# Two layer norms and two rounding passes moved from VectorE to ScalarE in a decoder block kernel

**Profiler page.** The page is one execution under the profiler, slowest core; times in us unless marked ns, Lnnn a source line. Parts: engine busy times, 40 slices in busy tenths (PEclk is TensorE's granted clock), DMA queues, the critical chain, the costliest instruction groups (busy, mean ns, idle before and its releaser), DMA issues.

```text
span 1043.1 us, 12507 instructions
## 1 busy us (share of the span) xinstructions
PE 628.5 (60%) x4290; PEld 468.9 (45%) x4298; DVE 806.0 (77%) x1274; ACT 669.8 (64%) x929; POOL 148.0 (14%) x151
## 2 busy tenths in 40 slices
PE   0304352152625778967887896888679877686600
PEld 0203242142514665755665565566557644454400
DVE  0834878979887799999989999999899988443155
ACT  7776836368424667957776785877678666474432
POOL 1100000010000103112210311121031023121211
PEclk9956676576865899989998998999899988797955
DMA  8600514001000200020002002000100200205035
GB/s 355 270 0 1 200 62 161 1 0 40 22 0 1 81 1 1 2 101 1 1 27 75 2 0 101 0 0 11 71 0 0 82 0 1 81 1 201 21 128 194
DMA packets 18398, 59.88 MB, mean 57 GB/s; under 512 B 1712, under 2 KB 1712, under 8 KB 15280
## 3 DMA queue, kind: packets, MB, share of 16 engines
q1 hardware_dynamic: 18352, 59.29, 15.3%
HBM read 46.70 MB, written 12.58 MB: 57 GB/s over the span
## 4 chain that ended last, share of the span: by engine, by line
DVE 34%; PE 25%; issue 19%; ACT 17%; POOL 2%; DMA 2%; DVEq 0%; SPq 0%; ACTq 0%; POOLq 0%
PE big L1352 8%; PE pair L1510 5%; PE hid L1498 5%; ACT work L533 3%; DVE work L1046 3%; DVE work L1052 3%; DVE work L994 2%; DVE work L1059 2%; DVE sm L1071 2%; DVE sm L974 1%; PE two L1462 1%; DVE work L882 1%; PE two L1432 1%; DMA work<-y_dram 1%; ACT work L596 1%
## 5 line engine op out<-in xcount | busy, mean ns | idle before, releaser
L1498 PE MATMUL hid<-work,w_late 128*128 128x256 f16 x1024 | 139.6, 296 | 28.4 <-ACT work L704 26.0
L1498 PEld LDWEIGHTS hid<-work,w_late 128*128 128x128 f16 x1024 | 107.2, 106 | 57.0 <-ACT work L704 31.4
L1510 PE MATMUL pair<-w_late,work 128*128 128x512 f16 x512 | 123.3, 387 | 9.0 <-POOL work L459 8.8
L1352 PE MATMUL big<-work,w_x 128*128 128x256 bf16 x1024 | 123.4, 281 | 5.1 <-DVE work L994 5.1
L1352 PEld LDWEIGHTS big<-work,w_x 128*128 128x128 fp8e4 x1024 | 103.4, 101 | 20.2 <-issue 5.6
L459 POOL TENSOR_TENSOR work<-work 128x512 f16<-128x512 f32 x64 | 86.5, 1352 | 166.0 <-ACT work L714 166.0
L994 DVE TENSOR_TENSOR work<-big,work 128x512 f32<-128x512 f32 x96 | 62.6, 682 | 23.0 <-PE big L1352 22.2
L1510 PEld LDWEIGHTS pair<-w_late,work 128*128 128x128 f16 x512 | 50.7, 100 | 62.4 <-POOL work L459 11.4
L704 ACT ACTIVATE work<-hid,pk,sc 128x256 f32<-128x256 f32 x128 | 65.3, 556 | 12.5 <-PE hid L1498 6.4
L712 ACT ACTIVATE work<-work,sc 128x512 f32<-128x512 f32 x64 | 46.2, 723 | 35.8 <-PE pair L1510 33.9
L464 POOL TENSOR_SCALAR sm<-sm 128x2 f32<-128x2 f32 x16 | 7.7, 484 | 428.7 <-DVE sm L1084 428.7
(11 more groups left out here) (183 smaller groups left out, 1503.0 us busy)
## 6 DMA issues: line engine op xcount, KB each, us to landing
work<-x SPq DMA_DIRECT2D x16, 512.0 KB, 5.4
work<-w SPq DMA_DIRECT2D x8, 1024.0 KB, 4.7
work<-wx SPq DMA_DIRECT2D x7, 1024.0 KB, 23.9
w_late<-wdt SPq DMA_DIRECT2D x4, 1024.0 KB, 13.8
work<-ctxt SPq DMA_DIRECT2D x8, 512.0 KB, 4.1
x_dram<-work SPq DMA_DIRECT2D x8, 512.0 KB, 3.2
y_dram<-work SPq DMA_DIRECT2D x16, 256.0 KB, 2.0
work<-x_dram SPq DMA_DIRECT2D x8, 512.0 KB, 5.8
```

The costliest lines, as they stand in the source:

```text
L1352: last = t.matmul(big[use % NB][:, j], w[:, k, n0 + j * P:n0 + (j + 1) * P], rhs[:, k], start=(k == 0), stop=(k == kn - 1))
L1498: last = t.matmul(hid[i][:], w1v[:, k, m * P:(m + 1) * P], part_[:, k], start=(k == 0 and n == 0), stop=(k == KD - 1 and n == 1))
L1510: last = t.matmul(pair[i][:], part_[:, o, i * P:(i + 1) * P], w2v[:, m], start=(m == 0 and n == 0), stop=(m == KH - 1 and n == 1))
```

**Old kernel.**

- median of 3 runs: 1047.35 us (1045.24 to 1050.54)
- profiled execution: its own time: 1044.89 us
- profiled execution: span: 1043.1 us
- TensorE (PE) matmul: 628.5 us busy, 60%
- VectorE (DVE): 806.0 us busy, 77%
- ScalarE (ACT): 669.8 us busy, 64%
- GpSimd (POOL): 148.0 us busy, 14%

**Computes.**

```python
def bitlinear(x, W, act_bits=8):
    ws = jnp.mean(jnp.abs(W)) + EPS
    Wq = jnp.clip(jnp.round(W / ws), -1.0, 1.0) * ws
    s = Qb / jnp.clip(jnp.max(jnp.abs(x), axis=-1, keepdims=True), EPS, None)
    xq = jnp.clip(jnp.round(x * s), -Qb - 1.0, Qb) / s
    return jnp.einsum('btd,od->bto', xq, Wq)

def attn(x):                                   # inner = 1024
    xc = depthwise_conv1d(bitlinear(rmsnorm(x, norm_w), input_proj_w), conv_w, conv_b, 2)[:, :T]
    dt = jnp.clip(jax.nn.softplus(bitlinear(xc, dt_proj_w)), 0.001, 1.0)
    b_t, c_t = split(jnp.clip(bitlinear(xc, x_proj_w), -5.0, 5.0))
    alpha = jnp.exp(jnp.clip(dt * -softplus(A_log), -10.0, 0.0))
    prefix = jnp.cumprod(alpha, axis=1)
    hseq = prefix * jnp.cumsum(dt * b_t / shifted(prefix), axis=1)
    return x + bitlinear(silu(nan_to_num(hseq * jnp.tanh(c_t))), out_proj_w)

def ffn(x):                                    # hidden = 2048, ternary W1 and W2
    return fp4_activation(gelu(x @ W1.T + b1) @ W2.T + b2)   # one scale for the whole tensor

x = _layernorm(x + attn(x))
x = _layernorm(x + wkv(k=x, v=ctx))            # recurrence over the tokens
x = _layernorm(x + ffn(x))
```

**Patch.** Both inner layer norms become ScalarE activations of the form x * scale + bias, with the inverse root as scale and minus mean times inverse root as bias; GpSimd makes this bias with two more small operations for each norm. The two rounding passes of the input x become ScalarE activations too, the adding of 1.5 * 2^23 as bias with the token's scale, the subtracting as bias. The steps stand at new places in ScalarE's list, and `x_quantised`, of which VectorE keeps only the small operations that make the scale, stands earlier in VectorE's list.

```diff
--- before.py
+++ after.py
@@ -177,7 +177,7 @@
         hscale, a1_scale, a2_scale, b1_max = col("hscale"), col("a1s"), col("a2s"), col("b1m")
         y_max = col("y_max", TT)
 
-        sm = sb("sm", [P, 64])
+        sm = sb("sm", [P, 68])
         ss, mx, rst, rx1, sr, m2, r2, s2, rw, tmp = (sm[:, 2 * n:2 * n + 2] for n in range(10))
         m3, r3, s3 = (sm[:, 58 + 2 * n:60 + 2 * n] for n in range(3))
         bn1 = sm[:, 20:32].rearrange("p (t s) -> p t s", t=TT)
@@ -187,6 +187,7 @@
         mv2 = sm[:, 50:54].rearrange("p (t s) -> p t s", t=TT)
         rs2 = sm[:, 54:56]
         ym = sm[:, 56:58]
+        nm1, nm2 = sm[:, 64:66], sm[:, 66:68]
 
 
         big = [ps(f"big{i}", [P, 2, T]) for i in range(NB)]
@@ -229,7 +230,7 @@
         m3_done = sig("m3_done", 4 * TT)
         yf_done, yq_done = sig("yf_done", TT), sig("yq_done", TT)
         st1_done, ag1_done = sig("st1_done", 2), sig("ag1_done", 2)
-        v1_done, rs1_done, x1_done = sig("v1_done"), sig("rs1_done"), sig("x1_done", 2)
+        v1_done, rs1_done, x1_done = sig("v1_done", 2), sig("rs1_done", 2), sig("x1_done", 2)
 
 
         v_in = sig("v_in", 16)
@@ -240,7 +241,7 @@
         num_done, den_done = sig("num_done", KD), sig("den_done", KD)
         ln_done, rd_done, q_done, y0_done = sig("ln_done"), sig("rd_done"), sig("q_done"), sig("y0_done")
         t2_done, st2_done, ag2_done = sig("t2_done", 2), sig("st2_done", 2), sig("ag2_done", 2)
-        v2_done, rs2_done, x2_done = sig("v2_done"), sig("rs2_done"), sig("x2_done", 2)
+        v2_done, rs2_done, x2_done = sig("v2_done", 2), sig("rs2_done", 2), sig("x2_done", 2)
         x2_out = sig("x2_out", 16)
         hi_done, lo_done = sig("hi_done"), sig("lo_done")
         hid_full, gelu_done = sig("hid_full", KH), sig("gelu_done", KH)
@@ -458,18 +459,22 @@
                 o = slice(2 * (q % 2), 2 * (q % 2) + 2)
                 g.tensor_tensor(hl[:, o], h[:, o], hh[:, o], ALU.subtract).then_inc(hl_done.sem, 1)
 
-            def rsqrt(b, ready, mv, rs, mid, done, eps):
+            def rsqrt(b, ready, mv, rs, nm, mid, done, eps):
 
                 wait_apart(pool, pool_held, ready, b)
                 g.tensor_scalar(rs, mv[:, :, 1], 1.0, eps, ALU.mult, ALU.add).then_inc(mid.sem, 1)
-                wait(pool, mid, b)
+                g.tensor_scalar(nm, mv[:, :, 0], -1.0, 0.0, ALU.mult, ALU.add).then_inc(mid.sem, 1)
+                wait(pool, mid, b, 1)
                 g.tensor_tensor(rs, rs, cst[:, 2:4], ALU.pow).then_inc(done.sem, 1)
+                wait(pool, mid, b, 2)
+                wait(pool, done, b, 1)
+                g.tensor_tensor(nm, nm, rs, ALU.mult).then_inc(done.sem, 1)
 
             def mixer_rsqrt(b):
-                rsqrt(b, ag1_done, mv1, rs1, v1_done, rs1_done, EPS / 4)
+                rsqrt(b, ag1_done, mv1, rs1, nm1, v1_done, rs1_done, EPS / 4)
 
             def mixed_rsqrt(b):
-                rsqrt(b, ag2_done, mv2, rs2, v2_done, rs2_done, EPS)
+                rsqrt(b, ag2_done, mv2, rs2, nm2, v2_done, rs2_done, EPS)
 
             def prologue():
                 b1_maximum()
@@ -585,6 +590,27 @@
                 wait(act, big_read, b - 1, 4)
                 s.activation(area["r1"], two[:, D:D + T], ACT.Identity, scale=ws["in"]).then_inc(r1_done.sem, 1)
 
+            def x_rounded(b):
+
+                wait(act, xs_done, b)
+                for i in range(TT):
+                    s.activation(xw[:, i], xw[:, i], ACT.Identity, scale=sr[:, i:i + 1], bias=rnd[:, 0:1]).then_inc(xf_done.sem, 1)
+                wait(act, xf_done, b)
+                wait(act, onx_full, b - 1)
+                s.activation(xi, xw, ACT.Identity, bias=rnd[:, 1:2]).then_inc(xi_done.sem, 1)
+
+            def mixer_norm(b):
+                wait(act, rs1_done, b)
+                wait(act, x2_out, b - 1)
+                wait(act, w_full, b - 1, 3)
+                for i in range(TT):
+                    s.activation(x1[:, i], xr[:, i], ACT.Identity, scale=rs1[:, i:i + 1], bias=nm1[:, i:i + 1]).then_inc(x1_done.sem, 1)
+
+            def mixed_norm(b):
+                wait(act, rs2_done, b)
+                for i in range(TT):
+                    s.activation(x1[:, i], x1[:, i], ACT.Identity, scale=rs2[:, i:i + 1], bias=nm2[:, i:i + 1]).then_inc(x2_done.sem, 1)
+
             def conv_tap(b, half):
 
                 for m in range(4 * half, 4 * half + 4):
@@ -720,6 +746,7 @@
                 weight("in", range(count["in"]))
                 x_squares(0)
                 weight("dt", range(count["dt"]))
+                x_rounded(0)
                 x_transposed(0)
                 conv_tap(0, 0)
                 conv_tap(0, 1)
@@ -737,6 +764,7 @@
                 alpha(0, 0)
                 softplus(0, 1)
                 alpha(0, 1)
+                x_rounded(1)
                 x_transposed(1)
                 sum_abs(0, 0)
                 weight_counted("w1")
@@ -758,6 +786,7 @@
                 x_squares(2)
                 alpha(1, 1)
                 y_rounded(0, 0)
+                x_rounded(2)
                 y_rounded(0, 1)
                 y_channels(0, 0)
                 y_channels(0, 1)
@@ -767,6 +796,7 @@
                 tanh(1)
                 conv_tap(2, 0)
                 conv_tap(2, 1)
+                mixer_norm(0)
                 keys(0)
                 silu(1, 0)
                 silu(1, 1)
@@ -783,10 +813,12 @@
                 at(x_squares, b + 2)
                 at(softplus_log, b + 1, 0)
                 at(softplus_log, b + 1, 1)
+                at(mixed_norm, b - 1)
                 at(alpha, b + 1, 0)
                 at(y_rounded, b, 0)
                 at(x2_high, b - 1)
                 at(alpha, b + 1, 1)
+                at(x_rounded, b + 2)
                 at(y_rounded, b, 1)
                 at(y_channels, b, 0)
                 at(x_transposed, b + 2)
@@ -797,6 +829,7 @@
                 at(conv_tap, b + 2, 0)
                 at(conv_tap, b + 2, 1)
                 at(tanh, b + 1)
+                at(mixer_norm, b)
                 at(gelu, b - 1, 1)
                 at(gelu, b - 1, 2)
                 at(keys, b)
@@ -938,12 +971,6 @@
                 t.reciprocal(sr, rx1).then_inc(xs_done.sem, 1)
                 wait(dve, xs_done, b, 3)
                 t.tensor_tensor(sr, sr, rst, ALU.mult).then_inc(xs_done.sem, 1)
-                wait(dve, xs_done, b, 4)
-                for i in range(TT):
-                    t.tensor_scalar(xw[:, i], xw[:, i], sr[:, i:i + 1], ROUND, ALU.mult, ALU.add).then_inc(xf_done.sem, 1)
-                wait(dve, xf_done, b)
-                wait(dve, onx_full, b - 1)
-                t.tensor_scalar(xi, xw, ROUND, None, ALU.subtract).then_inc(xi_done.sem, 1)
 
             def projected(b):
 
@@ -1094,14 +1121,6 @@
                         .then_inc(out_read.sem, 1)
                 statistics(b, xr, bn1, mv1, (out_read, 0), st1_done, ag1_done)
 
-            def mixer_norm(b):
-                wait(dve, rs1_done, b)
-                wait(dve, x2_out, b - 1)
-                wait(dve, w_full, b - 1, 3)
-                for i in range(TT):
-                    t.tensor_scalar(x1[:, i], xr[:, i], mv1[:, i, 0:1], rs1[:, i:i + 1], ALU.subtract, ALU.mult)\
-                        .then_inc(x1_done.sem, 1)
-
             def wkv_below(b):
                 wait(dve, ekv_done, b)
                 for m in range(KD):
@@ -1131,12 +1150,6 @@
                         wait(dve, x1_done, b)
                     t.tensor_tensor(x1[:, i], x1[:, i], two[:, i * D:(i + 1) * D], ALU.add).then_inc(t2_done.sem, 1)
                 statistics(b, x1, bn2, mv2, (t2_done, 0), st2_done, ag2_done)
-
-            def mixed_norm(b):
-                wait(dve, rs2_done, b)
-                for i in range(TT):
-                    t.tensor_scalar(x1[:, i], x1[:, i], mv2[:, i, 0:1], rs2[:, i:i + 1], ALU.subtract, ALU.mult)\
-                        .then_inc(x2_done.sem, 1)
 
             def x2_low(b):
 
@@ -1232,7 +1245,6 @@
                 state(1, 1)
                 mixer_out(0)
                 conv(2, 0)
-                mixer_norm(0)
                 conv(2, 1)
                 conv_scales(2, 0)
                 values(0)
@@ -1247,15 +1259,14 @@
                 at(product_out, b + 1, B_OUT, 0)
                 at(mixed, b - 1)
                 at(product_out, b + 1, B_OUT, 1)
-                at(mixed_norm, b - 1)
                 at(y_scales, b, 0)
                 at(x_maximum, b + 2)
+                at(x_quantised, b + 2)
                 at(ffn_out, b - 2)
                 at(x2_low, b - 1)
                 at(decay, b + 1, 0)
                 at(dt_b, b + 1, 0)
                 at(y_scales, b, 1)
-                at(x_quantised, b + 2)
                 at(recurrence, b + 1, 0)
                 at(product_out, b + 1, C_OUT, 0)
                 at(decay, b + 1, 1)
@@ -1267,7 +1278,6 @@
                 at(prefix, b + 1, 0)
                 at(mixer_out, b)
                 at(finite, b + 1, 0)
```

(1 more changed line is left out.)

**Estimate beforehand.** The prediction took VectorE to bound the batch loop: 2.3 us gained a batch, 14 us over six full batches, less about 3 us at the start, gave 11 us and so 1036 us, range 1023 to 1051.

**Effect.** The edit cost 1.6% of the run time.

| | before | after |
|---|---|---|
| median of 4 runs | 1046.48 us (1045.24 to 1050.54) | 1063.42 us (1062.11 to 1064.92) |
| ratio to before, 95% interval | | 1.0155 (1.0122 to 1.0189) |
| span of the profiled execution | 1043.1 us | 1060.3 us |
| VectorE busy | 806.0 us | 759.4 us |
| ScalarE busy | 669.8 us | 714.5 us |

The work moved as the diff says: 46.6 us off VectorE, 44.7 us onto ScalarE. The time went up by 1.6% all the same.

What follows compares the result with a forecast made beforehand.

Steps and rivals of the forecast that it cites:

- VectorE bounds the kernel here: Loop over the eight batches: VectorE busy 93.95 of 100 us, against 72.68 for ScalarE and 82.46 for TensorE.
- Second norm and rounding, 2.3 us a batch: Per batch: 0.7 us gained at the second norm, as VectorE continues its maximum meanwhile, and 1.6 us at rounding.
- I count nothing there: First norm, with GELU now behind it: VectorE's saving mostly met by a later TensorE, so no gain counted.
- Less about 3 us at the start: Kernel start: first rounding stands behind ScalarE's weight passes, taking about 3 us off the 14 us gain.
- The way to a slower kernel: Each batch: GpSimd's scales late, ScalarE idle some 3 us ahead of GELU, TensorE's chain followed; about 1056 us, slower 0.14.

**Why the prediction was wrong.**

The prediction said 1036 us, range 1023 to 1051; the time was 1063.42 us. **The main cause is that the first norm stood ahead of a GELU in ScalarE's list.** ScalarE waited there for the bias from GpSimd and then normed; TensorE's hidden layer waited for that GELU, the convolution's transposes stood behind the hidden layer, and VectorE waited for the transposes. With this norm put one step later, behind the GELU, and nothing else altered, the changed kernel took 1035.93 us: the order alone cost 27.5 us (about 29 us if each is set against the kernel before as it ran beside it: 1046.48 and 1049.12 us). The kernel before, given only the wait for the norm ahead of that GELU, took 1072.17 us; without it, 1049.12 us in the same set of runs. With the first norm alone put back on VectorE, the changed kernel took 1034.49 us.

- **"VectorE bounds the kernel here": right only for part of the loop.** It was busy 94 of 100 us before, and in the stretch from the convolution's rounding to the next first norm, what it was spared came out as time (2.6 us a batch of 2.7 us of work). In the stretch behind the first norm, TensorE's chain of GELU, hidden layer and transposes was as long as VectorE's work: in three of the five full batches before, VectorE waited 0.23 to 0.28 us for the transposes, so TensorE's chain was level with it and there was no slack to delay that chain. After the change it waited 6.00 to 8.72 us there in all five. The Trainium skill, "Perfetto Trace Analysis", section "Optimizing Scalar/DVE Operations", says that moving work to ScalarE may make sense where VectorE is saturated. With the same work moved, the runs bear this out in one order (0.9875 of the time before) and not in the other (1.0155).
- **Second norm and rounding, 2.3 us a batch: borne out.** The four stretches from the convolution's rounding to the next first norm fell from 282.8 to 272.4 us, 2.6 us each. With the second norm back on VectorE they took 276.1 us, so about 0.9 us a batch is the second norm (forecast 0.7). The other 1.7 (forecast 1.6) is what is left for the rounding with the place of its scales; no run put the rounding back alone.
- **First norm, "I count nothing there": the step that failed.** The prediction had seen that GELU would stand behind the norm and that TensorE already waited 2.49 us for it, and took the delay to be offset by what VectorE saved. But where VectorE is waiting for TensorE's transposes, its saving cannot pay for a delay of TensorE. In one batch of the timelines, GELU began 6.35 us after the norm's statistics (575.17 to 581.52) and before the change 2.80 us after them (574.06 to 576.86). The 3.5 us are the 2.03 us of waiting for GpSimd's bias and the 1.43 us of norming. Behind the longer wait TensorE's first 16 matmuls took 3.60 us instead of 2.74, at a lower clock, and the stretch to the convolution's rounding grew by 3.92 us (21.27 to 25.19). The five stretches from the norm's statistics to the convolution's rounding rose from 107.3 to 126.0 us, 3.7 us each.
- **The end of the pipeline was left out of the sum.** Where no batch comes after, the time rose by 10.5 us (262.4 to 272.9). With GELU ahead of the norm it was 266.9, so 6.0 us of that are the order too. With the second norm back on VectorE it was 270.8, so that norm costs about 2.1 us there; here ScalarE waited 3.80 us for its bias, with the rest of its list behind it. The last 2.4 us are not divided, and such small parts, from one execution each, are rough.
- **"Less about 3 us at the start": not borne out.** ScalarE's copy behind the first rounding began 3.4 us later (39.94 to 43.30 us), but by the first norm of batch 1 the changed kernel was 1.5 us ahead (390.6 to 389.1). In the kernel with GELU moved, whose lists are the same up to there, this point lay at 392.7, so single executions differ by more than the term, and no run shows it.
- **The way to a slower kernel, given a chance of 0.14 and 1056 us: this is what happened.** The prediction described it as late scales, ScalarE standing still some 3 us ahead of GELU in each batch, and hidden layer and convolution following. ScalarE stood still 1.88 to 2.03 us in the five full batches, and the norm itself held GELU up for another 1.43 us. Its time was 7 us too small. It had no term for the empty end, which lost 10.5 us, nor for TensorE's slower clock; how the 7 us divide was not measured.

The waits of the last batches, in the kernel after, by ScalarE's and TensorE's timeline; the last line is the kernel before, at the place of the line above it:

```profile
822.14 1.52 ACT L612 ACTIVATE work<-work,sm 128x512 f32<-128x512 f32 x2 [3.80 <-POOL sm L471]
...
856.64 1.52 ACT L607 ACTIVATE work<-work,sm 128x512 f32<-128x512 f32 x2 [7.56 <-POOL sm L471]
...
858.66 3.60 PE L1508 MATMUL hid<-work,w_late 128*128 128x256 f16 x16 [10.10 <-ACT work L730]
...
840.62 1.92 PE L1498 MATMUL hid<-work,w_late 128*128 128x256 f16 x16 [1.02 <-ACT work L704]
```

L612 is the second norm and L607 the first: with no convolution to do, ScalarE is early, and stands 7.56 us ahead of the norm with a GELU behind it that in the kernel before ran at once behind the tanh (839.05, then 840.01 us in its timeline). TensorE waited 10.10 us for it there, and 1.02 us before the change.

Not tried: the same order with a cheaper bias, so how much of the 3.5 us would go if GpSimd made it in fewer operations stays open.

**What to carry to other kernels.**

Each engine here works through its list in order, so a moved operation brings its wait with it: ask what stands behind it in the list, and whether the chain fed by that has time to spare. Work taken off the busiest engine pays only in the stretches where that engine is waited for; elsewhere a 3.5 us delay of another chain comes out in full, and here outweighed the gain. Put the operation behind whatever is already ready: the place of one line was worth 27.5 us.

**What the hardware showed that I had not expected.**

**TensorE's clock fell in the longer wait.** Granted clock around it, kernel after (PEclk is the column behind the five engines'):

```profile
core 0: us, PE busy (x) PEld busy (x) DVE busy (x) ACT busy (x) POOL busy (x), PEclk, DMA share, GB/s
570.00:576.00 6.00, 5.95 (x40) 3.67 (x38) 5.78 (x10) 6.00 (x14) 0.00 (x0) 1.00 0.00 1
576.00:582.10 6.10, 0.08 (x1) 0.00 (x0) 6.00 (x13) 4.07 (x7) 4.07 (x5) 0.79 0.00 0
582.10:585.70 3.60, 3.58 (x17) 2.55 (x18) 3.60 (x6) 2.33 (x4) 1.41 (x1) 0.50 0.00 0
585.70:588.00 2.30, 2.30 (x13) 1.12 (x11) 2.27 (x5) 0.71 (x2) 0.00 (x0) 0.86 0.03 7
588.00:600.00 12.00, 10.11 (x78) 7.47 (x77) 5.06 (x7) 9.99 (x16) 3.31 (x3) 1.00 0.01 1
```

After 6.04 us without a matmul the granted clock was 0.50, the level of 1.2 GHz, and 16 matmuls took 3.60 us; with GELU ahead of the norm it stayed at 1.00 around the same place, behind a wait of 2.49 us, and 16 took 1.92 us, so the lower level costs these 16 about 1.7 us. But the kernel before did not keep the full clock here either. Its window at this place:

```profile
577.40:580.00 2.60, 2.54 (x17) 1.96 (x18) 2.17 (x3) 2.26 (x5) 1.97 (x3) 0.69 0.03 6
```

Behind the same wait of 2.49 us its 16 matmuls took 2.74 us, and over its five full batches, behind waits of 1.87 to 2.50 us, they took 3.51, 3.19, 2.74, 1.92 and 1.92 us. In the kernel after, behind waits of 5.89 to 6.04 us, they took 3.25, 3.60, 3.60, 3.32 and 3.60 us. So against the kernel before, the slower clock adds about 0.8 us a batch on these 16 to what the longer wait costs. The Trainium skill, "TensorE: Matmul & The Clock Gate", section "Part 1: The HAM clock gate (the "warmup" mystery)", says that the clock is set by how busy the array has been lately, with 1.2 GHz when it has been idle; the 0.50 agrees.

**ScalarE's pass with scale and bias per partition took 0.805 us** for 128x512 in float32, where its pass with a scale alone takes 0.723. The prediction's sum had the second number for all six passes.

**The same GpSimd operation on 128x2 took 0.19 us or 0.96 us** (L465, at 540.53 and 576.98 us in the kernel after). At the second place VectorE was working from SBUF on two inputs; whether that is the reason was not tested.
